# A decoder kernel on one core: a score step in other PSUM banks, and three GpSimd steps at other places

## Chip, core and metric

The kernel runs on one core of one Trainium2 chip. The metric is the device time of one execution in microseconds. In the text PE is TensorE, DVE is VectorE, ACT is ScalarE, POOL is GpSimd and SP is SyncE.

## What is computed

One pre-norm decoder layer over four sequences of 512 tokens with 128 channels: self-attention with 16 heads of 64, cross-attention with 4 heads against 32 context rows, and a feed-forward part with 8 experts of which each token takes one. Each part is added to its input. What matters here is the self-attention, cut to its core:

```python
att = einsum('bhqd,bhkd->bhqk', q, k) / sqrt(hd)          # causal
S = maximum(att[:, 0], 0)                                 # head 0 alone; column 0 and the diagonal set to 0
FF = cumsum(roll(S, 1, axis=-2).at[:, 0, :].set(0), axis=-2)
att = att - FF[:, None]
keep = the eff_k smallest FF of each row (eff_k up to 101), and the diagonal
att = where(keep[:, None], att, -inf)
y = softmax(att) @ v                                      # then the output projection
```

So head 0 of a sequence has to be scored and pruned before any other head of that sequence can be finished.

## The kernel before, in words

**Units.** A batch is one sequence; tokens and keys stand in four tiles t = 0 to 3 of 128, and score tile t is 128 x 128(t+1) because of causality. The 16 heads are 8 pairs per batch, 32 pairs p in all. All eight PSUM banks (512 float32 columns each) are given by hand. Every engine has its own instruction list, and the lists meet by semaphores alone; the order on each engine is written out by hand, so whatever stands behind a wait on an engine waits with it.

**First stage.** For each batch TensorE computes head 0's scores, ScalarE takes them through a relu, GpSimd masks them (`head0_mask`, line 380), TensorE forms the running sums, ScalarE copies them out and GpSimd masks again (`ff_mask`, line 391). The result is F_all.

**Pruning.** VectorE takes the eight largest of each row (line 1259) and replaces them by a mark (line 1267), 13 rounds for each tile. Batch 0 is pruned alone, tiles 0 and 1 first, then tiles 2 and 3 (loop of line 1333). The next batches are pruned between the steps of the pairs. After the rounds `mark_dropped` (lines 1289 and 1290) turns what is left into a penalty, and the bias of tile t is penalty minus F_all. For batch 0 VectorE adds tiles 0, 1 and 3 itself (line 1299); GpSimd adds tile 2 (`add_ff(0, 2)`, line 522 by line 410), once the semaphore `marked` says that tile 2 is marked. VectorE waits for it in line 1353. It then sets `marked` a second time (line 1354), on which GpSimd refills `work` with batch 1 (`fill_work(1)`, line 524 by lines 417 and 418), and VectorE waits for that in line 1356.

**A pair.** GpSimd splits the projection weights (`fill_weights`, lines 405 and 401) and q and k (`split_qk`, lines 432 and 401) into a high and a low part; TensorE projects q and k with three matmuls each (`project`, line 831) into bank 7, ScalarE copies them out. TensorE computes the scores in three steps: step 0 is tile 3, step 1 tile 2, step 2 tiles 0 and 1 (`scores`, line 842). Each writes two banks, one for each head of the pair. VectorE adds the bias and takes the row's minimum (`biased`, line 1309), ScalarE takes the exponential (line 673), TensorE transposes the probabilities through banks 3 and 4 (line 886), ScalarE copies them out (line 678), TensorE multiplies with the values into bank 5, VectorE scales them (line 1322), and TensorE projects them into bank 6. VectorE's reciprocal of the sums (line 1316) releases GpSimd's `repeat_inverse` (line 426). While a pair is transposed and multiplied, the scores of the next one are computed.

**The first pair.** It has no pair before it. Its three score steps take the banks FIRST_BANKS, and VectorE takes its tiles in FIRST_ORDER. TensorE's list in this place (lines 991 to 1024) is: four value groups, score step 0, projections, small folds of the cross-attention through banks 5 and 6, score steps 1 and 2, the waits of lines 1019 and 1020, and four more value groups, whose banks stand in VBANKS. Then comes the loop of line 1094: `transpose_probs(0, 0)`, `scores(1, 0)`, the projection of pair 2's q part, `transpose_probs(0, 1)`, `scores(1, 1)`, the spread of the inverse, the rest of the transposes, the values, the projection of the k part and `scores(1, 2)`. For p = 0 the transposes wait in line 892 for all eight bias steps of the pair, because step 2's scores stand in banks 3 and 4, to which the transposes write.

**GpSimd's list in this place** (lines 478 to 524): the split of the value weights, `ff_mask(3)`, `split_qk(0)` and `(1)`, `fill_weights(1)`, `split_qk(2)` and `(3)`, `fill_weights(2)`, the selector `sel16` (a fill and a select over 8 x 1024 bf16, used by TensorE in line 1130 in the feed-forward part), a wait for `wide_done`, `add_ff(0, 2)`, `fill_work(1)`, and then the loop over the heads. Only SyncE issues DMAs.

The three lines that set the banks:

```python
VBANKS = [3, 4, 5, 3, 6, 7, 6, 7]
STEP_BANKS = ((0, 1), (2, 0), (1, 2))
FIRST_BANKS = ((0, 1), (2, 5), (3, 4))
```

Of the kernel before, what the change touches and what calls it, by code (L numbers as in the profile page):

```python
# [18 lines left out]
ALU = mybir.AluOpType  # L19
# [3 lines left out]
P = 128  # L23
B, T, C = 4, 512, 128
NT = T // P
# [11 lines left out]
E, FF = 8, 512  # L37
# [18 lines left out]
def program(nc, a, out):  # L56
    with ExitStack() as ctx:
        def sb(name, shape, dt=F32):
            return ctx.enter_context(nc.sbuf_tensor(name, shape, dt))

        def sem(name):
            return ctx.enter_context(nc.semaphore(name))
# [9 lines left out]
        sel16 = sb("sel16", [E, E, P], BF16)  # L72
# [149 lines left out]
        qk_read = sem("qk_read")  # L222
# [19 lines left out]
        neg_ready = sem("neg_ready")  # L242
# [36 lines left out]
        def tok(t):  # L279
            return slice(t * P, (t + 1) * P)  # L280

        def tile(buf, t):
            return buf[:, QOFF[t]:QOFF[t] + W[t]]

        def work_row(t):

            return work[:, WOFF[t] + PADS:WOFF[t] + PADS + W[t]]
# [6 lines left out]
        def part_of(g):  # L294
            return 4 + g

        VBANKS = [3, 4, 5, 3, 6, 7, 6, 7]
        FIRST_GROUPS = len(VBANKS)
        STEP_BANKS = ((0, 1), (2, 0), (1, 2))
        FIRST_BANKS = ((0, 1), (2, 5), (3, 4))  # L300
        FIRST_ORDER = ((0, 3), (0, 2), (0, 0), (0, 1), (1, 3), (1, 2), (1, 0), (1, 1))
        ORDER = ((0, 3), (1, 3), (0, 2), (1, 2), (0, 0), (0, 1), (1, 0), (1, 1))

        def score_tile(p, h, t):

            step = 2 if t < 2 else 3 - t
            at = (STEP_BANKS if p else FIRST_BANKS)[step][h]
            first = W[0] if t == 1 else 0
            return bank[at][:, first:first + W[t]]
# [56 lines left out]
        def _(pool):  # L366
            def own(ins):

                ins.then_inc(pool_own, 1)
                pool.wait_ge(pool_own, 1)  # L370
                pool.sem_inc(pool_own, -1)  # L371
# [8 lines left out]
            def head0_mask(b):  # L380

                for t in range(NT):
                    pool.wait_ge(s0_relu, 1)
                    pool.sem_inc(s0_relu, -1)
                    own(nc.gpsimd.affine_select(out=S0[b % 2][:, QOFF[t] + t * P:QOFF[t] + W[t]],
                                                in_=S0[b % 2][:, QOFF[t] + t * P:QOFF[t] + W[t]],
                                                compare_op=ALU.is_gt, fill=0.0, base=0, pattern=[[-1, P]],
                                                channel_multiplier=1))
                    nc.gpsimd.memset(S0[b % 2][:, QOFF[t]:QOFF[t] + 1], 0.0).then_inc(s0_ready, 1)

            def ff_mask(b):
                for t in range(NT):
                    pool.wait_ge(ff_read, 1)
                    pool.sem_inc(ff_read, -1)
                    d = F_all[:, b * CAUSAL + QOFF[t] + t * P:b * CAUSAL + QOFF[t] + W[t]]
                    nc.gpsimd.affine_select(out=d, in_=d, compare_op=ALU.is_ge, fill=-BIG, base=0,
                                            pattern=[[-1, P]], channel_multiplier=1).then_inc(F_ready, 1)

            def split_low(low_, full, high):

                return nc.gpsimd.tensor_tensor(low_, full, high.bitcast(F32), ALU.subtract)  # L401

            def fill_weights(pair):
                pair_w = w_in[:, 0:2 * D].rearrange("p (k d) -> p k d", k=2)[:, :, pair * P:(pair + 1) * P]
                own(nc.gpsimd.tensor_copy(W_HIGH[pair], pair_w))
                split_low(W_LOW[pair], pair_w, W_HIGH[pair]).then_inc(w_ready, 1)

            def add_ff(b, t):

                nc.gpsimd.tensor_tensor(tile(bias[b % 2], t), work_row(t),  # L410
                                        F_all[:, b * CAUSAL + QOFF[t]:b * CAUSAL + QOFF[t] + W[t]], ALU.subtract)\
                    .then_inc(bias_ready, 1)

            def fill_work(b):

                for t in range(NT):
                    nc.gpsimd.memset(work[:, WOFF[t]:WOFF[t] + PADS], PAD)
                    last = nc.gpsimd.tensor_copy(work_row(t), F_all[:, b * CAUSAL + QOFF[t]:b * CAUSAL + QOFF[t] + W[t]])  # L418
                last.then_inc(filled, 1)
# [9 lines left out]
            def split_qk(j):  # L429
                i, part = (j // 2) % 2, j % 2  # L430
                pool.wait_ge(qk_read, j + 1)
                own(nc.gpsimd.tensor_copy(qkh[i][:, part, :], qk[:, part, :]))  # L432
                split_low(qkl[i][:, part, :], qk[:, part, :], qkh[i][:, part, :]).then_inc(qk_ready, 1)
# [8 lines left out]
            def batch_inputs(b):  # L442
# [7 lines left out]
                                        pattern=[[-1, P]], channel_multiplier=1))  # L450
            own(nc.gpsimd.affine_select(out=before[:, :], in_=ones[:, :], compare_op=ALU.is_gt, fill=0.0, base=0,
                                        pattern=[[1, P]], channel_multiplier=-1))
            pool.sem_inc(const_pe, 1)
            power(0, LN_EPS)
            for b in range(1, B):
# [3 lines left out]
                                    pattern=[[-1, P]], channel_multiplier=1)  # L459
            for e in range(E):  # L460
# [2 lines left out]
            pool.sem_inc(const_dve, 1)  # L463
            head0_mask(0)
            ff_mask(0)

            head0_mask(1)
            pool.wait_ge(load_rest, REST)
# [14 lines left out]
            fill_weights(1)  # L483
            split_qk(2)
            split_qk(3)
            fill_weights(2)
            own(nc.gpsimd.memset(sel16[:, :, :], 1.0))
            own(nc.gpsimd.affine_select(out=sel16[:, :, :], in_=sel16[:, :, :], compare_op=ALU.is_equal, fill=0.0,
                                        base=0, pattern=[[-1, E], [0, P]], channel_multiplier=1))
            pool.wait_ge(wide_done, 1)  # L490
            pool.sem_inc(wide_done, -1)

# [27 lines left out]

            pool.wait_ge(marked, 1)
            add_ff(0, 2)
            pool.wait_ge(marked, 2)
            fill_work(1)
            for g in range(HEADS):
# [60 lines left out]
        def _(act):  # L586
# [38 lines left out]
            def qk_part(j):  # L625

                i, pair, part = (j // 2) % 2, (j // 2) % PAIRS, j % 2
                scale = 1.0 if part else -0.125
                bias_ = b_in[:, pair + PAIRS:pair + PAIRS + 1] if part else bq_neg[:, pair:pair + 1]
                act.wait_ge(qk_mm, j + 1)  # L630
                if j >= 2:
                    act.wait_ge(qk_ready, j - 1)
                activation(qk[:, part, :], bank[7][:, :], ACT.Identity, scale=scale, bias=bias_).then_inc(qk_read, 1)  # L633
# [52 lines left out]
            def v_evac(j, bank_):  # L686
                act.wait_ge(v_mm, j + 1)
                copy(VP[(j // NT) % 2][:, j % NT, :], bank[bank_][:, :]).then_inc(v_read, 1)
# [5 lines left out]
            for j in range(NT):  # L694
                v_evac(j, VBANKS[j])
            qk_part(2)
# [13 lines left out]
            for j in range(NT, FIRST_GROUPS):  # L710
                v_evac(j, VBANKS[j])
            exps(0, *FIRST_ORDER)
# [73 lines left out]
        def _(pe):  # L786
# [55 lines left out]
            def scores(p, step):  # L842

                i = p % 2
                if step == 0:
                    pe.wait_ge(qk_ready, 2 * p + 2)
                if p:
                    pe.wait_ge(neg_ready, 2 * NT * p + (0 if p == 1 and step == 0 else (-2, 1, 3)[step]))
                for t in STEPS[step]:
                    for n, (q_, k_) in enumerate(((qkh, qkh), (qkh, qkl), (qkl, qkh))):  # L850
                        for h in range(2):
                            s = slice(h * HD, (h + 1) * HD)
                            ins = mm(score_tile(p, h, t), q_[i][s, 0, tok(t)], k_[i][s, 1, 0:W[t]], start=(n == 0),  # L853
                                     stop=(n == 2))
                ins.then_inc(score_mm, 1)
# [32 lines left out]
                return ins  # L888

            def transpose_probs(p, h):  # L890
                if p == 0 and h == 0:
                    pe.wait_ge(neg_ready, 2 * NT)
                if h == 0 and side_done(2 * p):
                    pe.wait_ge(side_read, side_done(2 * p))
                pe.wait_ge(exp_done, negs(p, h, 1))
                if h:
                    pe.wait_ge(tr_read, 5 * p + 1)
                transposed(h, bank[3], 0, 0).then_inc(tr_mm, 1)
                if h:
                    pe.wait_ge(tr_read, 5 * p + 2)  # L900
                transposed(h, bank[4], 1, 0)
                transposed(h, bank[4], 3, T - P).then_inc(tr_mm, 1)
# [91 lines left out]
            for j in range(NT):  # L994
                if j == 3:
                    pe.wait_ge(v_read, 1)
                value_group(j, VBANKS[j])
            scores(0, 0)
# [16 lines left out]
            last.then_inc(fold_mm, 1)  # L1015
            pe.wait_ge(fold_read, 1)
            scores(0, 1)
            scores(0, 2)
            pe.wait_ge(qk_read, 4)
            pe.wait_ge(prune_over, 1)  # L1020
            for j in range(NT, FIRST_GROUPS):
                if j >= NT + 2:
                    pe.wait_ge(v_read, j - 1)
                value_group(j, VBANKS[j])

# [643 lines left out]
```

## Time and profile before

| what | value |
|---|---|
| median of 3 runs | 599.16 us (597.57 to 599.87) |
| the profiled execution | 597.43 us |
| its span, from the first to the last instruction | 595.7 us |
| mean granted TensorE clock | 0.988 of full speed |
| busy: TensorE, weight load | 558.1 us (94%), 375.7 us (63%) |
| busy: VectorE, ScalarE, GpSimd | 455.2 us (76%), 355.7 us (60%), 254.0 us (43%) |

All times inside the profile are those of one execution, counted from its span's start. Its own time is its span and 1.7 us around it, and it lies 1.7 us below the median of the runs. TensorE's busy share doesn't say that it works at its best, since its matmuls are pipelined and their ends are modelled. In a timeline a row gives the start, the duration, the engine, the line, the operation, what it writes and reads, the count of merged instructions, and in brackets the idle time of the engine before it with what ended it. Instructions of one engine overlap a little, so that the next may start before the last one's duration is over. A releaser with a q (POOLq, DVEq) is the engine's own sequencer, which handled a semaphore; "issue" is a wait for which the profile shows no releaser.

### The profile page before, as it was taken

Reading aid. Unit: us, or ns where it says so; the run is one execution under the profiler, and the core shown is the slowest. Engines: PE = TensorE matmul, PEld = TensorE weight load, DVE = VectorE, ACT = ScalarE, POOL = GpSimd, SP = SyncE. Lnnn points to the kernel's source line nnn. Section 1 sums busy time; section 2 is a strip of 40 time slices with the busy share of each in tenths; the row PEclk is TensorE's granted clock in tenths of the full one; section 3 lists DMA queues with packets and bytes.
Section 4 is the critical chain, followed back from the end, with each engine's and each line's share of the span. In section 5 each row is a group of like instructions: output and inputs, shape, how many; then the busy total and the mean of one; then the engine's idle time right before and its main releaser. Section 6 shows DMA issues by size and latency. Waiting matters only on the chain. (4 is left out here: it accounts for less than half of the span.)

```text
span 595.7 us, 11109 instructions
## 1 busy us (share of the span) xinstructions
PE 558.1 (94%) x3370; PEld 375.7 (63%) x3370; DVE 455.2 (76%) x1630; ACT 355.7 (60%) x916; POOL 254.0 (43%) x371
## 2 busy tenths in 40 slices
PE   7899759999999999999999999999888999999995
PEld 5556545566666666666666656666565777877774
DVE  4899979999679999769999856456557748577543
ACT  1464558778888888887887878787671131310201
POOL 3357556654463344364354365656661211201102
PEclk8999979999999999999999999999999999999998
DMA  8200000000000000000000000000000000000000
GB/s 303 92 1 2 0 2 1 1 2 2 1 1 2 2 2 1 1 2 1 2 0 2 2 2 2 0 2 1 2 1 1 0 2 19 0 1 19 1 19 18
DMA packets 4475, 7.58 MB, mean 13 GB/s; under 512 B 650, under 2 KB 3242, under 8 KB 4163
## 3 DMA queue, kind: packets, MB, share of 16 engines
q1 hardware_dynamic: 4418, 6.90, 3.4%
q8 instruction: 27, 0.44, 0.3%
q14 instruction: 30, 0.24, 0.1%
HBM read 5.85 MB, written 1.05 MB: 12 GB/s over the span
## 5 line engine op out<-in xcount | busy, mean ns | idle before, releaser
L673 ACT ACTIVATE prob<-neg,low 128x384 f32<-128x384 f32 (+3 forms) x256 | 140.8, 555 | 21.0 <-DVE low L1309 21.0
L1267 DVE MATCH_REPLACE8 work<-best,work 128x131 f32<-128x131 f32 (+1 forms) x208 | 97.6, 481 | 0.0
L886 PE MATMUL bank<-ident,prob 128*128 128x128 f32 x640 | 87.1, 275 | 10.0 <-DVE low L1309 6.3
L1259 DVE MAX8 best<-work 128x8 f32<-128x131 f32 (+1 forms) x208 | 89.0, 485 | 4.9 <-POOL work L418 4.6
L886 PEld LDWEIGHTS bank<-ident,prob 128*128 128x128 f32 x640 | 74.7, 142 | 24.6 <-DVE low L1309 6.8
L678 ACT COPY probT<-bank 128x512 f32<-128x512 f32 x160 | 87.1, 586 | 1.2 <-PE bank L886 1.2
L432 POOL CAST qkh<-qk 128x512 fp32r<-128x512 f32 x64 | 39.2, 612 | 113.8 <-ACT qk L633 113.6
L401 POOL TENSOR_TENSOR qkl<-qk,qkh 128x512 fp32r<-128x512 f32 x64 | 82.2, 1284 | 11.8 <-POOLq L371 10.8
L865 PE MATMUL bank<-probT,VP 128*64 128x128 f32 (+3 forms) x512 | 76.0, 439 | 0.0
L1309 DVE CUSTOM_DVE_ANT_0 neg<-bank,room 128x512 f32<-128x512 f32 (+3 forms) x128 | 55.9, 484 | 24.8 <-PE bank L853 24.8
L1309 DVE CUSTOM_DVE_ANT_0 neg<-bank,bias 128x512 f32<-128x512 f32 (+3 forms) x128 | 55.6, 482 | 13.6 <-PE bank L853 10.2
L853 PE MATMUL bank<-qkh 64*128 64x512 f32 (+3 forms) x256 | 51.5, 399 | 6.0 <-DVE low L1309 3.4
L865 PEld LDWEIGHTS bank<-probT,VP 128*64 128x64 f32 x512 | 31.7, 136 | 34.9 <-issue 33.5
L673 ACT ACTIVATION_READ_ACCUMULATOR prob<-neg,low 128x1 f32 x256 | 48.9, 191 | 0.0
L426 POOL COPY inv_cols<-inv 128x512 f32<-128x512 f32 x32 | 19.5, 610 | 56.0 <-DVE inv L1316 56.0
L853 PEld LDWEIGHTS bank<-qkh 64*128 64x128 f32 x256 | 24.1, 185 | 29.7 <-issue 18.0
L853 PE MATMUL bank<-qkl,qkh 64*128 64x512 f32 (+3 forms) x256 | 41.5, 320 | 0.0
L853 PE MATMUL bank<-qkh,qkl 64*128 64x512 f32 (+3 forms) x256 | 41.4, 319 | 0.0
L633 ACT ACTIVATE qk<-bank,bq_neg 128x512 f32<-128x512 f32 x32 | 22.0, 688 | 26.4 <-PE bank L829 26.3
L875 PE MATMUL bank<-room,w_proj 128*128 128x512 f32 x64 | 36.0, 645 | 1.4 <-DVE room L1322 1.4
L377 POOL TENSOR_SCALAR rstd<-mv 128x4 f32<-128x4 f32 x15 | 3.5, 235 | 79.2 <-POOLq L376 79.2
L684 ACT COPY inv_wide<-bank 128x512 f32<-128x512 f32 x32 | 18.8, 587 | 25.5 <-PE bank L916 25.5
(215 smaller groups left out, 1128.3 us busy)
## 6 DMA issues: line engine op xcount, KB each, us to landing
w<-in_w SPq DMA_DIRECT2D x1, 2048.0 KB
x<-in_x SPq DMA_DIRECT2D x4, 256.0 KB, 6.0
w_in<-in_w_in SPq DMA_DIRECT2D x1, 1024.0 KB, 5.7
out<-bias SPq DMA_DIRECT2D x3, 256.0 KB, 2.3
w_proj<-in_w_proj SPq DMA_DIRECT2D x1, 512.0 KB
w_in<-in_w_v SPq DMA_DIRECT2D x1, 512.0 KB
w<-in_w SPq DMA_DIRECT2D x1, 256.0 KB
out<-bias SPq DMA_DIRECT2D x4, 64.0 KB, 1.6
```

The lines of the kernel that those rows point to most:

```text
L401: return nc.gpsimd.tensor_tensor(low_, full, high.bitcast(F32), ALU.subtract)
L432: own(nc.gpsimd.tensor_copy(qkh[i][:, part, :], qk[:, part, :]))
L633: activation(qk[:, part, :], bank[7][:, :], ACT.Identity, scale=scale, bias=bias_).then_inc(qk_read, 1)
L673: activation(tile(prob[h], t), tile(neg[h], t), ACT.Exp, scale=-1.0, bias=low[h][:, t:t + 1], accum_out=total[:, t, h:h + 1]).then_inc(exp ...
L678: copy(probT[:, m, :], bank[4 if m % 2 else 3][:, :]).then_inc(tr_read, 1)
L853: ins = mm(score_tile(p, h, t), q_[i][s, 0, tok(t)], k_[i][s, 1, 0:W[t]], start=(n == 0), stop=(n == 2))
L865: last = mm(bank[5][h * HD:(h + 1) * HD, k * P:T], VP[half % 2][:, k, c], probT_cols(k, h), start=(k == 0), stop=(k == 2))
L875: ins = mm(bank[6][:, :], w_proj[:, pair, :], y, start=(pair == 0), stop=(pair == PAIRS - 1))
L886: ins = nc.tensor.transpose(to[:, first + (t - k) * P:first + (t - k + 1) * P], prob[h][:, QOFF[t] + k * P:QOFF[t] + (k + 1) * P], ident[: ...
L1259: v.max(best[:, t, :], row).then_inc(pick_own[t], 1)
L1267: v.match_replace(row, best[:, t, :], row, MARK).then_inc(pick_own[t], 1)
L1309: v.tensor_tensor_reduce(out=tile(neg[h], t), in0=score_tile(p, h, t), in1=tile(bias[b % 2], t), scale=1.0, scalar=3.0e38, op0=ALU.add, op ...
```

## The change

The third score step of the first pair (tiles 0 and 1) goes to banks 6 and 7 in place of 3 and 4, and the last four value groups to banks 3 and 4 in place of 6 and 7. The wait of the first transposes for all eight bias steps is gone. TensorE's wait for the fourth copy of q and k (which reads bank 7) stands one score step earlier. GpSimd fills the selector right behind `ff_mask(0)`, and prepares the weights of pair 2 behind `add_ff(0, 2)`. No instruction that computes is added or removed.

```diff
@@ -294,10 +294,10 @@
         def part_of(g):
             return 4 + g
 
-        VBANKS = [3, 4, 5, 3, 6, 7, 6, 7]
+        VBANKS = [3, 4, 5, 3, 3, 4, 3, 4]
         FIRST_GROUPS = len(VBANKS)
         STEP_BANKS = ((0, 1), (2, 0), (1, 2))
-        FIRST_BANKS = ((0, 1), (2, 5), (3, 4))
+        FIRST_BANKS = ((0, 1), (2, 5), (6, 7))
         FIRST_ORDER = ((0, 3), (0, 2), (0, 0), (0, 1), (1, 3), (1, 2), (1, 0), (1, 1))
         ORDER = ((0, 3), (1, 3), (0, 2), (1, 2), (0, 0), (0, 1), (1, 0), (1, 1))
 
@@ -463,6 +463,9 @@
             pool.sem_inc(const_dve, 1)
             head0_mask(0)
             ff_mask(0)
+            own(nc.gpsimd.memset(sel16[:, :, :], 1.0))
+            own(nc.gpsimd.affine_select(out=sel16[:, :, :], in_=sel16[:, :, :], compare_op=ALU.is_equal, fill=0.0,
+                                        base=0, pattern=[[-1, E], [0, P]], channel_multiplier=1))
 
             head0_mask(1)
             pool.wait_ge(load_rest, REST)
@@ -483,10 +486,6 @@
             fill_weights(1)
             split_qk(2)
             split_qk(3)
-            fill_weights(2)
-            own(nc.gpsimd.memset(sel16[:, :, :], 1.0))
-            own(nc.gpsimd.affine_select(out=sel16[:, :, :], in_=sel16[:, :, :], compare_op=ALU.is_equal, fill=0.0,
-                                        base=0, pattern=[[-1, E], [0, P]], channel_multiplier=1))
             pool.wait_ge(wide_done, 1)
             pool.sem_inc(wide_done, -1)
 
@@ -520,6 +519,7 @@
 
             pool.wait_ge(marked, 1)
             add_ff(0, 2)
+            fill_weights(2)
             pool.wait_ge(marked, 2)
             fill_work(1)
             for g in range(HEADS):
@@ -888,8 +888,6 @@
                 return ins
 
             def transpose_probs(p, h):
-                if p == 0 and h == 0:
-                    pe.wait_ge(neg_ready, 2 * NT)
                 if h == 0 and side_done(2 * p):
                     pe.wait_ge(side_read, side_done(2 * p))
                 pe.wait_ge(exp_done, negs(p, h, 1))
@@ -1015,8 +1013,8 @@
             last.then_inc(fold_mm, 1)
             pe.wait_ge(fold_read, 1)
             scores(0, 1)
+            pe.wait_ge(qk_read, 4)
             scores(0, 2)
-            pe.wait_ge(qk_read, 4)
             pe.wait_ge(prune_over, 1)
             for j in range(NT, FIRST_GROUPS):
                 if j >= NT + 2:
```

## Rows read from the trace of the kernel before

**Rows 1.** Waits of TensorE over the whole kernel: total us, times, longest

```profile
PE bank L886 <- DVE low L1309: 6.3, 1, 6.3
```

**Rows 2.** Timeline of GpSimd, 70 to 81 us: start, duration, engine, line, operation

```profile
71.73 1.32 POOL L401 TENSOR_TENSOR qkl<-qk,qkh 128x512 fp32r<-128x512 f32 x1 [0.18 <-POOLq L371]
73.00 0.53 POOL L405 CAST kept<-w_in 128x256 fp32r<-128x256 f32 x1
74.00 1.11 POOL L401 TENSOR_TENSOR kept<-w_in,kept 128x256 fp32r<-128x256 f32 x1 [0.48 <-POOLq L371]
...
77.53 0.99 POOL L410 TENSOR_TENSOR bias<-work,F_all 128x384 f32<-128x384 f32 x1 [0.28 <-POOLq L491]
...
79.88 0.61 POOL L418 COPY work<-F_all 128x512 f32<-128x512 f32 x1
```

**Rows 3.** Timeline of VectorE, 71 to 83 us

```profile
71.82 1.45 DVE L1289 TENSOR_SCALAR work<-work 128x384 f32<-128x384 f32 x1
...
73.81 0.69 DVE L1299 TENSOR_TENSOR bias<-work,F_all 128x512 f32<-128x512 f32 x1
...
75.32 0.08 DVE L1309 DVE_READ_ACCUMULATOR2_ANT low<- 128x1 f32 x1
78.56 0.55 DVE L1309 CUSTOM_DVE_ANT_0 neg<-bank,bias 128x384 f32<-128x384 f32 x1 [3.15 <-issue]
...
81.23 1.68 DVE L1259 MAX8 best<-work 128x8 f32<-128x131 f32 x4
```

**Rows 4.** Timeline of TensorE, 70 to 98 us

```profile
70.96 0.22 PE L853 MATMUL bank<-qkh 64*128 64x128 f32 x2
...
74.66 0.39 PE L829 MATMUL bank<-wvh,xl 128*128 128x512 f32 x1
81.37 1.97 PE L886 MATMUL bank<-ident,prob 128*128 128x128 f32 x8 [6.33 <-DVE low L1309]
...
86.29 1.24 PE L886 MATMUL bank<-ident,prob 128*128 128x128 f32 x8
...
94.78 1.09 PE L886 MATMUL bank<-ident,prob 128*128 128x128 f32 x8 [0.36 <-ACT prob L673]
...
97.52 1.04 PE L886 MATMUL bank<-ident,prob 128*128 128x128 f32 x8
```

**Rows 5.** Timeline of VectorE: the first three reciprocals and a bias step

```profile
86.27 0.19 DVE L1316 RECIPROCAL inv<-total 128x8 f32<-128x8 f32 x1
...
86.94 0.09 DVE L1309 DVE_READ_ACCUMULATOR2_ANT low<- 128x1 f32 x1
...
97.98 0.19 DVE L1316 RECIPROCAL inv<-total 128x8 f32<-128x8 f32 x1
...
109.32 0.18 DVE L1316 RECIPROCAL inv<-total 128x8 f32<-128x8 f32 x1
```

**Rows 6.** Timeline of GpSimd, the first step after ff_mask(0)

```profile
32.10 0.29 POOL L385 TENSOR_SCALAR_AFFINE_SELECT neg<-neg 128x128 f32<-128x128 f32 x1 [7.02 <-POOLq L384]
```

**Rows 7.** Timeline of VectorE, a 384-column mark of a later batch

```profile
337.05 0.36 DVE L1289 TENSOR_SCALAR work<-work 128x384 f32<-128x384 f32 x1
```

**Rows 8.** Timeline of ScalarE, 70 to 81 us

```profile
70.18 0.69 ACT L633 ACTIVATE qk<-bank,b_in 128x512 f32<-128x512 f32 x1
...
75.57 0.72 ACT L673 ACTIVATE prob<-neg,low 128x512 f32<-128x512 f32 x1
...
79.15 0.61 ACT L673 ACTIVATE prob<-neg,low 128x384 f32<-128x384 f32 x1 [2.77 <-DVE low L1309]
...
80.64 0.71 ACT L673 ACTIVATE prob<-neg,low 128x512 f32<-128x512 f32 x1
```

**Rows 9.** Two stretches: busy of PE, PEld, DVE, ACT, POOL; PEclk; DMA share; GB/s

```profile
12.00:15.00 3.00, 3.00 (x6) 0.77 (x5) 2.71 (x20) 0.98 (x2) 2.32 (x4) 0.50 1.20 415
...
80.00:86.00 6.00, 4.63 (x17) 3.36 (x18) 6.00 (x24) 3.97 (x14) 0.49 (x1) 0.50 0.00 0
```

**Rows 10.** Timeline of TensorE near the start

```profile
9.79 0.63 PE L794 MATMUL bank<-ident,room 128*128 128x128 f32 x4 [2.15 <-PEq L792]
```

## The prediction

> **What bounds the kernel now.** I read the waits of the whole kernel first. TensorE is short of work in few places; its longest single wait is 6.3 us in the transposes of line 886, for the last of VectorE's eight bias steps of pair 0 [rows 1]. So the place to read is the seam between batch 0's pruning and the first pair, 70 to 94 us.
>
> I then followed that seam engine by engine in the timelines. GpSimd ends the split of pair 1's k part at 73.05, prepares pair 2's weights (73.00 to 75.11), fills the selector (to 77.25), and only then adds the bias tile t=2, 77.53 to 78.52 [rows 2]. VectorE is through with its own part at 75.40, idles 3.15 us for that tile, runs the other seven bias steps from 78.56, and at 81.23 begins an unbroken row of work [rows 3]. Its mark for tile 2, on which GpSimd's addition also depends, is set behind the step that ends just before 71.9, where its next one starts [rows 3]. So GpSimd's order alone makes the tile late: 4.1 us lie between its free moment and line 410. TensorE has nothing from 75.05 to 81.37, as its transposes write banks 3 and 4, where VectorE still reads scores [rows 4].
>
> What comes after sets the end. VectorE's reciprocals stand at 86.27, 97.98 and 109.32 [rows 5]: gaps of 11.71 and then 11.34. In each pair VectorE and TensorE release one another, so an earlier start of this loop is carried to the end unless something is late next. I found no transfer on which the later stages wait.
>
> **The change, part by part.** *Selector to after ff_mask(0).* A fill and a select; they fill the time from the weights' end at 75.11 to the waits ahead of line 410 at 77.25, 2.1 us [rows 2]. The new place is followed by 7.02 us in which GpSimd is idle, up to 32.10 [rows 6]. Cost 0, covered by that idle time; without it everything of batch 1 behind it would be 2.1 later. Both ends of this term are 0 as 4.9 us of idle time remain. No DMA queue is passed by either move, and neither step issues a DMA.
>
> *Pair 2's weights to behind add_ff(0, 2).* The cast (0.53) and the subtraction (1.11 beside VectorE) leave the way of the bias tile and now stand in front of fill_work(1) [rows 2]. Their user is TensorE's projection for pair 2, between its first and second transposes (81.37 and 86.29) [rows 4]; they will be there near 76.3. Cost 0 there. Their new cover is VectorE's seven bias steps, which take 2.67 (78.56 to 81.23) [rows 3].
>
> *The bias tile.* GpSimd is free at 73.05. The waits before line 410 took 0.28, so the addition starts at 73.3 and, with its 0.99, ends at 74.3 [rows 2]. If nothing else moves, VectorE never waits: it goes on at 75.40 in place of 78.56, a gain of 3.15. The other end comes from the two engines meeting in SBUF. VectorE's marking of 384 columns took 1.45 while GpSimd's subtraction ran to 73.05 [rows 2, 3], and 0.36 where it was left alone [rows 7]: it stood still until GpSimd was done. In the other direction GpSimd's weight subtraction needed 1.11 beside VectorE's subtraction at 73.81 [rows 2, 3]. After the change GpSimd's addition (73.3 to 74.3) lies across the place where VectorE's own addition for t=3 begins, 73.81 at the latest. If that waits until 74.3, it ends at 75.0 (0.69 each), 0.5 later than before, and the first bias step ends at 75.9 in place of 75.40. The gain is then 78.56 - 75.9 = 2.65. Bounds: 2.65 and 3.15. I take 2.65, since the nearest row is the one of 1.45 us, with the same order (GpSimd first, VectorE held).
>
> The Trainium skill, "SBUF — State Buffer", section "SBUF: two separate sides", says that a GpSimd operation and a VectorE operation with two SBUF inputs exclude each other for the whole instruction. By that rule the term is 2.65; without it, 3.15. The trace agrees in the row of 1.45 us.
>
> *fill_work(1) behind the weights.* It would be late next. GpSimd: 74.3, the cast held by VectorE's addition until 75.0, so cast and subtraction end near 76.3; mark 2 is set at 75.9; the copies take 1.8 (from 0.18 after 78.52 to 80.49) [rows 2], end 78.1. VectorE ends its bias steps at 75.9 + 2.67 = 78.6. Margin 0.5: cost 0. If the weights take 0.5 longer it is used up, and each further tenth costs a tenth.
>
> *Banks and the dropped wait.* The third score step goes to banks 6 and 7, the second value groups to 3 and 4, which had been read out by then. The new place of the wait for the fourth q/k read costs nothing: ScalarE ends it at 70.87 [rows 8], and TensorE's third score step began at 70.96 [rows 4]; queued behind it are that step and the value groups, which have 6 us of idle time after them. Cost 0 to 0.05, hidden. Without the wait for all eight bias steps the transposes of head 0 need just ScalarE's fourth exponential. The first would start at 75.9 (75.57 before) and takes 0.8; the next three need 1.49 (79.15 to 80.64) [rows 8]. So TensorE starts at 78.2 in place of 81.37. The wait for all eight now stands at pair 1's first scores, which come behind the transposes; by then (78.6) VectorE is done or nearly so.
>
> *TensorE's side of the loop.* In the profile TensorE ran at half clock (1.2 GHz) from 80 to 86 [rows 9]. Transposes, scores and projection took 4.92 us (81.37 to 86.29); the same three took 2.74 in pair 1, at full clock (94.78 to 97.52) [rows 4]. It thus came late to the first pair's second scores, and the gap of that pair was 11.71 in place of 11.34 [rows 5]: 0.37 lost. After the change, with the same half clock, it starts at 78.2, is through at 83.1, and its second transposes (1.24) end by 84.4. The bias step that it then needs ends 0.76 after the reciprocal (86.27 to 87.03) [rows 5], so at 86.27 - 2.65 + 0.76 = 84.4. TensorE is no longer late. Bounds: 0 and 0.37; I take 0.37, since it would be there even at half clock.
>
> **Sum:** 2.65 + 0.37 = 3.0 us. The profiled execution has a span of 595.7 and a time of 597.43, so it becomes 592.7 and 594.4. The median of the runs, 599.16, lies 1.7 above that execution; it becomes 596.2. A difference of about 0.5% (3.0 us) is what a measurement can tell from no change, so this forecast lies right on that bound.
>
> **Rivals.** *No collision in SBUF.* GpSimd's addition slips in beside VectorE's marks. For it: they overlap for less than 1 us. Against it: the 1.45. Gain 3.15 + 0.37 = 3.5: 595.7. Chance 0.14.
>
> *The clock takes part of it back.* The idle time shrinks from 6.33 to about 3.1, but at the start an idle time of 2.15 before 9.79 [rows 10] was followed by half clock from 12 to 15 [rows 9]. In the new order TensorE could be through early with its second transposes (at full clock by 78.2 + 2.74 + 1.24 = 82.2) and idle about 2 us until 84.4, so that half clock falls on the unbroken stretch up to pair 1's last scores. Half clock for 3 us does the work of 3 x 2.74/4.92 = 1.7 and loses 1.3. Gain 1.7: 597.5. For it: two idle times instead of one. Against it: each is shorter. Chance 0.14. The Trainium skill, "TensorE: Matmul & The Clock Gate", Part 1, says that the moment of the change differs from run to run; no row of a single execution can show that.
>
> *GpSimd's new order makes the refill late.* The refill of the pruning's buffer for batch 1 comes 1 us behind VectorE's bias steps. For it: the weights now stand before it, and their subtraction already once took 1.11. Against it: the margin of 0.5. Gain 2.0: 597.2. Chance 0.08.
>
> *Slower: TensorE cold through the first pairs.* The same mechanism, but lasting. From pair 1's second scores TensorE has no slack. Each us at half clock there loses 0.45 (1 - 2.74/4.92), so the change turns into a loss once half clock lasts more than 3.0/0.45 = 6.7 us beyond 84.4. Ten us lose 4.5: 599.16 - 3.0 + 4.5 = 600.7. Against it: TensorE is nearly without a pause there, and in the profile of before its clock rose again in just such a stretch. Chance 0.04; to be slower by 0.5% takes 6.0/0.45 = 13 us at half clock, which I give 0.02 of it.
>
> **How the numbers follow.** The forecast has 0.60; as 3.0 us is the bound itself, half of that counts as faster: 0.30 + 0.14 = 0.44. Slower 0.02. Same: 0.30 + 0.14 + 0.08 + 0.02 = 0.54. Range: at its lower end the case without collision (595.7) less 1 us for the median (the three runs lie within 2.3 us of each other, so it may well be off by 1): 594.7. At its upper end the clock's case, 597.5, plus 0.9 for the same reason: 598.4.
>
> **What would show each step.** Right: line 410 starts near 73.3; VectorE's addition at about 73.7 is recorded with some 1.3 us rather than 0.69; its seven bias steps start near 75.9, its next MAX8 at 78.6; TensorE's transposes at 78.2 follow an exponential; the first reciprocal stands at 83.6 and the next two follow at 11.3 each. Selector steps at 25 to 27.4, with the select at 32.10 unmoved. Wrong: VectorE's addition at 0.69 (then the gain is 3.5); an idle time before the MAX8, with GpSimd's copy as releaser; a first gap above 11.5 with half clock beyond 84.4; or a gain at the first reciprocal that is gone by the last pair's, which would mean that something else sets the later loop.

## The result, and the profile after

The changed kernel's median is 595.26 us (594.53 to 596.62, 9 runs) against 599.16 us; the ratio is 0.9940, 95% interval 0.9927 to 0.9953, so 3.6 us (2.8 to 4.4) less. It was measured again on another chip beside more runs of the kernel before: 0.9946 (0.9932 to 0.9961), 3.2 us less. The forecast was 596.2, that is 3.0 less.

The profiled executions alone would mislead: the spans are 595.7 and 594.9, 0.8 apart. Two things outside the change lie between them, as shown further down. So the reading goes by the pruning's end, VectorE's fill of `side_mark` right behind its last round, and follows the gain up to the last of the 32 pairs' reciprocals. VectorE's timeline at these two marks, first before, then after:

```profile
70.90 0.06 DVE L1343 MEMSET side_mark<- 128x1 f32 x1 [0.18 <-DVEq L1272]
...
443.59 0.20 DVE L1316 RECIPROCAL inv<-total 128x8 f32<-128x8 f32 x1 [1.03 <-ACT prob L673]
```

```profile
71.43 0.06 DVE L1341 MEMSET side_mark<- 128x1 f32 x1 [0.18 <-DVEq L1270]
...
441.22 0.20 DVE L1314 RECIPROCAL inv<-total 128x8 f32<-128x8 f32 x1 [1.03 <-ACT prob L673]
```

After the change VectorE's line numbers are 2 lower, and TensorE's from line 892 on.

The timeline of GpSimd, changed kernel, answers [rows 2] and [rows 6]:

```profile
26.67 1.09 POOL L467 TENSOR_SCALAR_AFFINE_SELECT sel<-sel 8x1024 bf16<-8x1024 bf16 x1 [0.17 <-POOLq L371]
32.80 0.29 POOL L385 TENSOR_SCALAR_AFFINE_SELECT neg<-neg 128x128 f32<-128x128 f32 x1 [5.05 <-POOLq L384]
...
72.30 1.33 POOL L401 TENSOR_TENSOR qkl<-qk,qkh 128x512 fp32r<-128x512 f32 x1 [0.18 <-POOLq L490]
73.59 1.13 POOL L410 TENSOR_TENSOR bias<-work,F_all 128x384 f32<-128x384 f32 x1
74.67 0.46 POOL L405 CAST kept<-w_in 128x256 fp32r<-128x256 f32 x1
75.31 0.99 POOL L401 TENSOR_TENSOR kept<-w_in,kept 128x256 fp32r<-128x256 f32 x1 [0.18 <-POOLq L371]
...
77.87 0.61 POOL L418 COPY work<-F_all 128x512 f32<-128x512 f32 x1
```

The selector (fill at 25.56, select up to 27.76) takes 2.2 us of an idle time of which 5.05 are left. The bias tile is added right behind the split, and the refill ends at 78.48.

VectorE, the same kernel, answers [rows 3] and [rows 5]:

```profile
72.39 1.45 DVE L1287 TENSOR_SCALAR work<-work 128x384 f32<-128x384 f32 x1
73.76 1.10 DVE L1288 SCALAR_TENSOR_TENSOR work<-work,drop 128x128 f32<-128x128 f32 x1
75.01 0.69 DVE L1297 TENSOR_TENSOR bias<-work,F_all 128x512 f32<-128x512 f32 x1
75.90 0.69 DVE L1307 CUSTOM_DVE_ANT_0 neg<-bank,bias 128x512 f32<-128x512 f32 x1 [0.20 <-DVEq L1213]
...
76.53 0.55 DVE L1307 CUSTOM_DVE_ANT_0 neg<-bank,bias 128x384 f32<-128x384 f32 x1
...
79.20 1.68 DVE L1257 MAX8 best<-work 128x8 f32<-128x131 f32 x4
...
84.25 0.18 DVE L1314 RECIPROCAL inv<-total 128x8 f32<-128x8 f32 x1
...
95.57 0.19 DVE L1314 RECIPROCAL inv<-total 128x8 f32<-128x8 f32 x1
```

The second bias step follows the first with no idle time. Counted from the pruning's end it starts at 5.10 in place of 7.66, a gain of 2.56. The first reciprocal stands at 12.82 in place of 15.37, and the gap to the second is 11.32 in place of 11.71: from there on the gain is 2.94. At the last pair's reciprocal it is 2.90 (369.79 against 372.69), so the loop carries it unchanged.

TensorE, the same kernel, answers [rows 1] and [rows 4]:

```profile
78.98 1.09 PE L886 MATMUL bank<-ident,prob 128*128 128x128 f32 x8 [3.29 <-ACT prob L673]
80.00 0.64 PE L853 MATMUL bank<-qkh 64*128 64x512 f32 x2
...
82.87 1.41 PE L886 MATMUL bank<-ident,prob 128*128 128x128 f32 x8
85.05 0.45 PE L853 MATMUL bank<-qkh 64*128 64x384 f32 x2 [0.77 <-DVE low L1307]
```

The idle time is 3.29 in place of 6.33 and ends with an exponential. The transposes run at full clock; half clock comes behind them, and TensorE still has to wait 0.77 for VectorE.

Two things set the two profiled executions apart outside the seam. The pruning ends 0.53 later in after. That isn't the selector: GpSimd's last select of `ff_mask(0)`, just ahead of the selector's new place, already starts 0.53 later (25.32 against 24.79), and from there to the pruning's end both need 46.11. And the part behind the last reciprocal takes 153.7 in place of 152.1. In the stretches the columns are those of [rows 9]; first before, then after:

```profile
452.00:456.00 4.00, 3.63 (x20) 2.21 (x21) 2.35 (x4) 0.22 (x1) 0.00 (x0) 1.00 0.00 0
```

```profile
452.00:456.00 4.00, 4.00 (x15) 3.02 (x15) 2.83 (x5) 0.38 (x1) 0.00 (x0) 0.57 0.00 0
```

TensorE was granted half clock at the start of the feed-forward part in after and not in before. It isn't the change: a second profile of the kernel before had it too (tail 153.6), and one of the changed kernel had not (152.1).

### The profile page after: what moved, and what is told of

Its sections match the earlier page's. It is cut to its first block and busy times, and to the rows that moved or that the text cites. A ratio compares the mean times of both kernels' runs of the same rounds, so it can differ in the third digit from the quotient of the medians.

```text
span 594.9 us, 11107 instructions
## 1 busy us (share of the span) xinstructions
PE 559.0 (94%) x3370; PEld 376.3 (63%) x3370; DVE 455.8 (77%) x1630; ACT 355.8 (60%) x916; POOL 254.2 (43%) x371
```

## The experiments

Twelve runs follow, each compared with the kernel before on its own chip; two of them repeat the kernel before and the changed kernel. "Warm" stands for a kernel with extra matmuls in TensorE's idle time, explained below. For each profile the table gives the start of GpSimd's last q/k cast and of the second bias step, and the last reciprocal, all counted from the pruning's end, and the tail behind that reciprocal (us).

```
kernel                  ratio (95% interval)      cast  2nd bias  last recip.  tail
before                  1                         0.04  7.66      372.69       152.1
before again            0.9994 (0.9978, 1.0010)   0.04  7.65      372.28       153.6
banks only              0.9995 (0.9979, 1.0012)   0.82  8.26      372.97       152.2
before, warm            1.0004 (0.9986, 1.0022)   0.67  8.30      372.97       152.2
before, q/k later       0.9998 (0.9980, 1.0016)   1.55  8.84      373.42       156.8
changed                 0.9940 (0.9927, 0.9953)   0.08  5.10      369.79       153.7
changed again           0.9946 (0.9932, 0.9961)   1.28  4.88      369.76       152.1
changed, warm           0.9943 (0.9927, 0.9958)   1.35  4.90      369.86       152.2
GpSimd's moves only     0.9928 (0.9911, 0.9944)   0.04  5.05      369.63       153.6
selector only           0.9947 (0.9928, 0.9967)   0.38  5.36      370.01       153.8
changed, q/k later      0.9984 (0.9959, 1.0008)   1.92  4.98      370.36       153.8
weights three times     1.0013 (0.9993, 1.0034)   0.97  4.29      373.72       153.7
VectorE adds both       0.9899 (0.9878, 0.9920)   4.43  3.26      369.23       152.3
the same, warm          0.9906 (0.9886, 0.9925)   4.42  3.26      367.89       152.2
```

**The kernel before again.** No edit.

> The kernel before, unchanged, for a second profile and as a null comparison. Theory (the time of TensorE's half clock after the idle time differs between executions, and the kernel before pays for it): ratio 1.000 within 0.002; the gap between the first two reciprocals lies anywhere from 11.34 (half clock short) to 12.4 (half clock longer than the 5.3 us of busy time seen before), later gaps 11.3. Rival (the first gap is fixed): 11.7 again.

The ratio is 1 as expected, and the first gap was 11.36 here, against 11.71 in the first profile, with the same restart of VectorE at 7.65. So TensorE's term is not a fixed one. Half clock lay from 79.8 to 86.8 in the first profile and from 79.4 to 86.2 in this one, which counted from the pruning's end is 0.9 earlier at its end. All executions of the kernel before, on the three chips of these runs, lie between 596.9 and 602.3.

**GpSimd's moves alone, and the banks alone.** The diff split in its two halves:

```diff
             ff_mask(0)
+            own(nc.gpsimd.memset(sel16[:, :, :], 1.0))
...
-            fill_weights(2)
-            own(nc.gpsimd.memset(sel16[:, :, :], 1.0))
...
             add_ff(0, 2)
+            fill_weights(2)
```

```diff
-        VBANKS = [3, 4, 5, 3, 6, 7, 6, 7]
+        VBANKS = [3, 4, 5, 3, 3, 4, 3, 4]
-        FIRST_BANKS = ((0, 1), (2, 5), (3, 4))
+        FIRST_BANKS = ((0, 1), (2, 5), (6, 7))
-                if p == 0 and h == 0:
-                    pe.wait_ge(neg_ready, 2 * NT)
```

> GpSimd's two moves alone; banks, value banks and the transposes' wait as before. Theory: VectorE's seven bias steps start as early as with the whole change, the eighth ends at 79.2 on its clock, and TensorE's transposes start then, 0.3 later than with the whole change, which TensorE can afford because it idled 0.77 before pair 1's second scores: gain 3.3 to 3.8 us, all or nearly all of the change's. Rival (both halves are needed, since the wait for all eight bias steps holds TensorE): at most 2.5 us.

> The banks, the moved wait for the fourth q/k copy and the dropped wait alone; GpSimd's order as before. Theory: VectorE still starts its seven bias steps 3.15 us late; TensorE's transposes start 0.7 us sooner, by ScalarE's fourth exponential, so only the first pair's surplus (11.71 to 11.34) comes back: gain 0.3 to 0.8 us. Rival (the bank conflict was what held the loop): 2 us or more.

GpSimd's half gives all of it: 0.9928 (0.9911 to 0.9944), that is 4.3 us where 3.3 to 3.8 had been expected, and 369.63 at the last reciprocal, as good as the whole change. The banks give nothing that can be measured: 0.9995 (0.9979 to 1.0012), at most 1.3 us. The forecast's 0.3 to 0.8 for them lies inside that interval and is not shown. TensorE's timeline with GpSimd's moves alone says why the banks are not needed:

```profile
79.17 1.09 PE L886 MATMUL bank<-ident,prob 128*128 128x128 f32 x8 [3.73 <-DVE low L1309]
```

Counted from the pruning's end (71.30) the transposes start at 7.87, for VectorE's eighth bias step; with the banks they start at 7.55, for an exponential. These 0.3 us go into the 0.77 for which TensorE waits later anyway; with GpSimd's moves alone 0.41 of that wait are left.

**The selector alone, with the banks.** The third pair's weights stay ahead of the bias tile.

> Banks and the selector's move, the third pair's weights still ahead of the bias tile of t=2. Theory (the tile's time on GpSimd sets VectorE): the addition begins 2.1 us before its old place, VectorE idles about 1.0 us in place of 3.15, gain 2.1 + 0.4 = 2.5 us. Rival (the meeting in SBUF costs the same wherever the addition stands, or the weights' place is free): 3.3 us or more.

0.9947 (0.9928 to 0.9967), 3.2 us, with an interval wide enough for the theory's 2.5 and for the rival's 3.3, so the times don't decide. In the profile VectorE idled 1.27 for the tile, and the last reciprocal is 0.2 to 0.4 later than with both moves. So with the selector gone, the weights' place is worth 0.2 to 0.4 us between profiles: without them in front, VectorE is held by the meeting in SBUF instead.

**The q/k chain made later,** in the kernel before and in the changed one:

```diff
+            for _ in range(2):
+                copy(inv_wide[:, :], xnT_all[:, 0:T]).then_inc(act_own, 1)
+                act.wait_ge(act_own, 1)
+                act.sem_inc(act_own, -1)
             qk_part(3)
```

> The kernel before with two extra 512-column copies on ScalarE ahead of its fourth q/k copy, so that GpSimd's split of pair 1's k part starts 1.3 to 1.5 us later against the pruning's end. Theory (in the kernel before, VectorE's seven bias steps hang on GpSimd's list, and so on the q/k chain, one to one): the second bias step moves from 7.65 after the pruning's end to 9.0 to 9.2, the time rises by 1.3 to 1.5 us (ratio 1.0022 to 1.0025). Rival (the measured gain is above the profile's for another reason, and the q/k chain has slack): no change.

> The changed kernel with the same two copies. Theory: the bias tile of t=2 is added about 1.4 us later, but the marks of VectorE are then no longer held by GpSimd's split, so the second bias step stays within 0.3 us of 5.1 after the pruning's end; the refill of the work buffer comes about 1.4 us later and makes the next MAX8 wait up to 0.5 us. Loss against the changed kernel 0 to 0.6 us, ratio to before 0.993 to 0.995. Rival: the full 1.4 us are lost here too (ratio about 0.9965).

In the profiles the second bias step moved from 7.65 to 8.84 in the kernel before, a little less than the expected 9.0 to 9.2, and stayed at 4.98 in the changed one, as expected. The times don't go along. The first ratio is 0.9998 (up to 1.0016), below the 1.0022 expected; its runs stand in two groups, 598.2 to 599.0 and 601.2 to 602.7. The groups differ in the mean granted clock, 0.989 to 0.993 in the first and 0.981 to 0.987 in the second. The profile is of the slowest, and its part behind the last reciprocal is 4.7 us longer than in the first profile of before (156.8 against 152.1), with half clock from 454.8 to 461.6 and from 564.4 to 567.6; that is outside the seam. The second is 0.9984, so about 2.6 us were lost where 0 to 0.6 were expected, and four of ten runs took 600.4 or more. The one profile shows 0.6 of that: TensorE's transposes start 10.5 after the pruning's end in place of 7.55, and the first gap is 11.74. The copies hold TensorE too, as its wait for the fourth q/k copy now stands ahead of the third score step:

```profile
73.88 0.42 PE L857 MATMUL bank<-qkh 64*128 64x128 f32 x2 [1.32 <-ACT qk L633]
```

From 74.0 to 77.4 it then ran at half clock, in the value groups. With the old place of the wait (the kernel before with the copies) it idled 0.63, one step later, and the value groups ran at full clock. So the wait's new place, which costs nothing while the chain is on time, isn't free when the chain is late, and this experiment moves more than GpSimd's split. The five executions from 599.75 on have a mean clock of 0.983 to 0.986, the other five one of 0.989 to 0.993. Where the slower ones lose their time isn't in a profile, so this stays open.

**The weights three times,** ahead of the refill:

```diff
             add_ff(0, 2)
+            own(nc.gpsimd.tensor_copy(W_HIGH[2], pair_two))
+            own(split_low(W_LOW[2], pair_two, W_HIGH[2]))
+            own(nc.gpsimd.tensor_copy(W_HIGH[2], pair_two))
+            own(split_low(W_LOW[2], pair_two, W_HIGH[2]))
             fill_weights(2)
```

> The changed kernel with the preparation of the third pair's weights made three times in a row behind the bias tile, 2 x 1.5 us more on GpSimd ahead of the refill. Theory (the refill has a margin of 0.7 us by the profile of after): VectorE's next MAX8 waits 2.2 to 2.4 us for GpSimd's copy, and the time rises by as much less what the loop's start gives back: 1.9 to 2.4 us, ratio about 0.9975. Rival (the cover is longer): under 1 us.

```profile
81.60 1.69 DVE L1262 MAX8 best<-work 128x8 f32<-128x131 f32 x4 [3.16 <-POOL work L418]
```

VectorE's timeline: the MAX8 now waits 3.16 for GpSimd's copy. 3.0 us more on GpSimd turn up in full, as the margin of 0.72 (79.20 less 78.48) was not there in this execution, whose q/k chain ran 0.9 later. The expected wait was 2.2 to 2.4, the expected loss 1.9 to 2.4. In fact the whole gain is gone (1.0013), more than the wait: the first gap was 12.89, and TensorE, which had waited 4.25 for VectorE ahead of pair 1's second scores, ran at half clock from 88.2 to 91.6. That looks like the mechanism of the clock's rival, brought about by a longer wait; it was not tried with TensorE kept busy.

**TensorE kept busy in its idle time,** with the kernel before and with the changed one (bank 7 and 16, bank 3 and 8):

```diff
+            pe.wait_ge(v_read, FIRST_GROUPS)
+            for _ in range(16):
+                mm(bank[7][:, 0:P], ones[:, :], ones[:, :], start=True, stop=True)
```

> The kernel before with 16 matmuls on constants (into bank 7, read by nobody) in TensorE's idle time ahead of the first transposes. Theory (half clock after that idle time costs up to 0.4 us in the first pair, and more in executions where it lasts longer): the three steps from the first to the second transposes take 2.8 us in place of 4.9, the first gap of the reciprocals is 11.34, VectorE's restart is unchanged, gain 0 to 0.6 us, ratio 0.999 to 1.000. Rival (the clock accounts for what the change measured beyond the 2.6 to 2.9 us of its profile): 1.0 us or more.

> The changed kernel with 8 such matmuls (into bank 3) in its shorter idle time. Theory: TensorE already waits 0.77 us for VectorE ahead of pair 1's second scores, half clock or not, so that wait grows to 2 us or more and the time stays: within 0.3 us of the changed kernel, ratio to before 0.993 to 0.994. Rival (TensorE's clock sets the first pairs of the changed kernel too): 0.8 us or more below it.

TensorE's timeline with the kernel before so filled:

```profile
77.46 3.84 PE L1028 MATMUL bank<-ones 128*128 128x128 f32 x32 [0.68 <-ACT VP L688]
83.14 1.09 PE L886 MATMUL bank<-ident,prob 128*128 128x128 f32 x8 [1.84 <-DVE low L1313]
...
85.86 1.03 PE L886 MATMUL bank<-ident,prob 128*128 128x128 f32 x8
88.84 0.45 PE L853 MATMUL bank<-qkh 64*128 64x384 f32 x2 [1.95 <-DVE low L1313]
```

From the first to the second transposes it takes 2.72 in place of 4.92, and then waits 1.95 for VectorE. The first gap is 11.31. Yet the ratio is 1.0004 (0.9986 to 1.0022), and 0.9943 with the changed kernel, as without. In these two kernels half clock in this place is worth 0.4 us at most in a profile and nothing that the times show. It doesn't explain the gain.

**VectorE adds both tiles,** and GpSimd leaves SBUF alone until then:

```diff
-            split_qk(3)
...
-            pool.wait_ge(marked, 1)
-            add_ff(0, 2)
-            fill_weights(2)
             pool.wait_ge(marked, 2)
             fill_work(1)
+            split_qk(3)
+            fill_weights(2)
...
-            own(add_ff(0, lambda t: tile(bias[0], t), (3,)))
-            biased(0, FIRST_ORDER[0:1])
-            dve.wait_ge(bias_ready, 1)
+            own(add_ff(0, lambda t: tile(bias[0], t), (2, 3)))
             v.memset(mark[:, 0:1], 0.0).then_inc(marked, 1)
-            biased(0, FIRST_ORDER[1:])
+            v.memset(side_mark[:, 1:2], 0.0).then_inc(bias_ready, 1)
+            biased(0, FIRST_ORDER)
```

> The changed kernel, but VectorE adds the bias tile of t=2 itself (0.55 us) and GpSimd does nothing that reads SBUF until VectorE's marks and additions are over: refill, then the split of pair 1's k part, then the third pair's weights. Theory (VectorE loses 1.1 us to the split and 0.8 us to the addition in the changed kernel): first bias step at 2.8 to 3.0 after the pruning's end in place of 4.47, all eight in a row, next MAX8 at 6.1 in place of 7.77; TensorE starts 0.3 us sooner only, bound by ScalarE's value copies, and sets the loop then: 1.0 to 1.7 us below the changed kernel, ratio to before 0.990 to 0.992. Rival (VectorE isn't held by GpSimd; the long marks are a matter of VectorE alone): no better than the changed kernel.

> The kernel in which VectorE adds both bias tiles, with the same 8 matmuls. Theory: VectorE is 1.8 us earlier there than in the changed kernel and TensorE sets the loop (first gap 12.63 in place of 11.32), partly because it ran at half clock from 81 to 84; kept at full clock it is 0.8 to 1.3 us sooner at pair 1's last scores, ratio to before 0.988 to 0.9895. Rival (TensorE is held by ScalarE's copies and exponentials, not by the clock): no gain over the version without these matmuls, 0.990.

VectorE's timeline of the first of the two:

```profile
72.11 0.35 DVE L1285 TENSOR_SCALAR work<-work 128x384 f32<-128x384 f32 x1
72.37 0.28 DVE L1286 SCALAR_TENSOR_TENSOR work<-work,drop 128x128 f32<-128x128 f32 x1
72.81 1.16 DVE L1295 TENSOR_TENSOR bias<-work,F_all 128x384 f32<-128x384 f32 x2
...
74.22 0.69 DVE L1305 CUSTOM_DVE_ANT_0 neg<-bank,bias 128x512 f32<-128x512 f32 x1
```

The mark of 384 columns takes 0.35 in place of 1.45 and the small one 0.28 in place of 1.10. VectorE does one addition more and is at its first bias step 2.64 after the pruning's end, in place of 4.47. This beats both kernels: 0.9899 (0.9878 to 0.9920) where 0.990 to 0.992 had been expected; by the ratio that is 6 us below before, between the medians (594.52 and 599.45) 4.9. At the last reciprocal its profile is only 3.5 below that of before (369.23 against 372.69), so a part of the measured gain isn't in the seam of this execution and stays unexplained. Two things were changed together here, VectorE's second addition and GpSimd's later split; what each is worth alone was not measured. The transposes start 7.84 after the pruning's end, 0.3 later than in the changed kernel where 0.3 sooner had been expected. The first gap is 12.63, because TensorE is the late one now:

```profile
81.00:84.00 3.00, 3.00 (x12) 2.05 (x9) 3.00 (x12) 2.19 (x6) 0.62 (x2) 0.51 0.00 0
```

With the idle time filled that gap is 11.31, and the last reciprocal comes 1.3 earlier, as forecast. The times don't tell the two apart (0.9906 against 0.9899, on two chips), and the 0.988 to 0.9895 that had been expected was missed.

**The changed kernel again.** No edit.

> The changed kernel again, for a second profile on the same chip as the others. Theory (the seam gives 2.6 us, 0.4 more where TensorE had come late, and up to 0.6 to 0.9 more in executions whose q/k chain runs late against the pruning, since the kernel before passes that on and this one doesn't): ratio 0.9935 to 0.9945; from the pruning's end the second bias step at 4.5 to 5.2, first gap 11.3. Rival (the gain measured first, 3.9 us between medians, was partly another chip's): ratio above 0.995.

```profile
72.25 0.35 DVE L1287 TENSOR_SCALAR work<-work 128x384 f32<-128x384 f32 x1
...
73.83 0.69 DVE L1307 CUSTOM_DVE_ANT_0 neg<-bank,bias 128x512 f32<-128x512 f32 x1 [0.20 <-DVEq L1213]
...
76.60 0.55 DVE L1307 CUSTOM_DVE_ANT_0 neg<-bank,bias 128x384 f32<-128x384 f32 x1 [2.06 <-issue]
...
79.56 1.69 DVE L1257 MAX8 best<-work 128x8 f32<-128x131 f32 x4 [0.20 <-POOL work L418]
```

Here (pruning's end at 71.72) GpSimd's cast comes 1.28 behind the pruning's end, so nothing holds VectorE's marks; instead it idles 2.06 for the tile, and 0.20 for the refill. The second bias step stands at 4.88 all the same. So the profiles of the changed kernel, with and without the extra matmuls, agree at the last reciprocal (369.76 to 369.86) for a cast between 0.08 and 1.35, while those with GpSimd's old order go from 372.3 to 373.4. With the chain made later still (cast at 1.92) the changed kernel too was 0.6 later, 370.36.

## Why the prediction was right

**What bounds it: right.** GpSimd's order made the bias tile late; moving it alone gives the whole gain.

**The bias tile: right in size, off in place.** 2.65 was forecast and 2.56 measured. But the operation held was not VectorE's addition, which kept its 0.69. By the prediction's own sign that meant a gain of 3.5, and the sign misled. GpSimd's addition followed the split without the 0.28 of before, at 73.59, and so got ahead of the small mark, which took 1.10 in place of 0.28 (0.48 before). The mark of 384 columns is held by the split in both kernels (1.45). From the pruning's end to the first bias step VectorE needs 4.47 in place of 3.80: 0.67 lost, against my 0.5. So the size came out partly by luck. That the hold is real, and not a matter of VectorE alone, is shown by the kernel that keeps GpSimd away. The row of 1.45 on which the prediction rested its rule is that of a step with one SBUF input, `work`, and not with two; the small mark and the additions have two. By the rule of the Trainium skill, "SBUF — State Buffer", section "SBUF: two separate sides", the later of the two waits for the whole instruction; the trace agrees in the mark that took 1.10 beside GpSimd's addition and 0.28 alone. The rival without a collision is refuted for this execution. In the second profile of the changed kernel the two don't meet, and the wait for the tile takes its place at nearly the same cost (4.88 against 5.10).

**TensorE's side: right in this pair of profiles, but no constant.** 11.71 became 11.32, 0.39 against 0.37. A second profile of the kernel before had 11.36, so the term is 0 to 0.4 from one execution to the next.

**The selector, the weights, the banks: right, cost 0.** The refill's margin was 0.72 in the profile (0.5 forecast), but -0.2 in the second profile, with its late q/k chain. The rival of the late refill is thus true in part, at 0.2 us.

**The clock's rival and the slower one: half clock came, but harmless.** It began at 80.2, behind the first transposes, and ended at 83.6, at which time TensorE had 0.77 to spare. It took TensorE's slack and not the loop's time.

**The size.** 3.0 was forecast, 3.6 (2.8 to 4.4) and 3.2 measured. The steps were read from an execution of before in which the q/k chain came 0.04 behind the pruning's end. Both profiles of the kernel before show that; in two variants that keep GpSimd's old order (banks only; before, warm) it came up to 0.8 later by itself, which the old order passes on (7.65 to 8.30) and the new one doesn't. Between profiles the gain at the last reciprocal thus lies between 2.5 (372.28 - 369.79) and 3.2 (372.97 - 369.76). That the kernel before often runs with a late chain, and so owes the rest of the 3.6 to it, is not shown. Another cause was left untested: how often half clock falls on the part behind the last reciprocal, at 1.5 us each. Beside the experiments, the 19 of 71 executions of the kernel before with a mean granted clock of 0.988 or more took 598.7 on average, the others 599.8; the seven of 15 of the changed kernel with 0.991 or more took 594.5 to 595.3, the others 596.0 to 597.3. A different share of such executions would move the medians, and no profile of each was compared for it. Wherever the chain was late by itself (0.38 to 1.35 in the table), TensorE's half clock near the start lay between 18 and 26 us, and where it was not, between 11 and 16; that the one causes the other was not tried.

## What to carry to other kernels

Where two engines' lists meet once, at a seam, sum up what the late engine does between its last real dependency and the step that is waited for, and move what nobody needs yet into an idle time or behind that step; here 4.1 us of such work were worth 3.2 to 3.6. Then look at what the earlier step now runs beside: a short VectorE step can be stretched to the length of a GpSimd one, and it can be cheaper to let VectorE do both and keep GpSimd out. Read a gain of some tenths of a per cent between common marks in several profiles and not between two spans, which here showed 0.8 of 3.6 us.

## What the hardware showed that I had not expected

The granted clock doesn't follow TensorE's idle time closely. After 3.29 us of idle time the transposes ran at full clock, and half clock came when TensorE had been busy for over 1 us; after 2.86 us in the second profile of the changed kernel it didn't come at all, and after the same 2.86 us in the kernel where VectorE adds both tiles it came 1.6 us behind the end of the idle time. The stretch behind 452 us had half clock in one of the two profiles of either kernel and not in the other, at 1.5 us of time each.

A VectorE step of 128 columns took 1.10 us beside a GpSimd addition that had started 0.17 us before it, and 0.28 alone. This hold of 0.82 us is more than VectorE needs for the whole 384-column addition (0.55 in the kernel where it adds both tiles). What it costs when the VectorE step starts first was not measured.
